# Four VectorE copies of turned rows, one behind each turn instead of four together

## The chip, the cores and the metric

One core of a Trainium2 chip runs the kernel. The metric is the device time of one execution in microseconds (us).

## The reference

A graph network of three layers over 6250 nodes of 256 values and 200,000 edges is followed by a feed-forward layer that only the best half of the nodes go through.

```python
# graph part: h = x W; sum over edges with norm dinv[src] * dinv[dst]; + b; relu in layers one and two
x = x + gnn(layernorm(x), W1, b1, W2, b2, W3, b3, edge_index)
xn = layernorm(x)
weights = xn @ wr + br
sel = xn[top k - 1 nodes by weight]          # 3124 rows
y = (gelu(sel @ w1 + b1) @ w2 + b2) * weight of the row
out = x + xn, and y added on the chosen rows
```

## The kernel before

**Tiles and units.** The nodes are 49 tiles of 128 rows. For each layer and each target tile TensorE sums products of an adjacency block (or, for the last tiles, of a one-hot block and rows gathered by an indirect transfer) with the rows of the layer, 512 columns wide. Each such matmul is a unit `u`; there are 5749 (`UNITS`), in one order over all three layers. Every other engine's program is a list of pieces of work hung on numbers of units: `upto` on VectorE walks through the units and issues what is due at each. The number is a place in the engine's own program order, not a time: an engine that is behind simply does the piece later. All engines work their lists strictly in order, and wait on semaphores.

**The end of layer three.** The units that matter here are the last 54. On TensorE they are the last dense tile (number 146 in the order of sums), with the gathered tile 145 interleaved until unit UNITS-31. VectorE has, in this order: `own_rows(145)` at UNITS-35; `sum_tile(145)`, `add_x`, `spread_of_tile` and `spread_of_group(7)` at UNITS-30; `rooted_group(7)` at UNITS-26 (it needs a square root that ScalarE makes from `spread_of_group`); `norm_tile` for tiles 45, 46 and 47 at UNITS-24, -18 and -12; `sum_tile(146)` and what follows it at UNITS, when the last dense sum is complete. `norm_tile` is four profiled entries, on L1108, L1109 and L1110 (two).

**The first rows of the feed-forward layer.** The choice of the first 13 slots of 128 chosen rows is made while layer three still runs. GpSimd has fetched the rows of slots 0 to 3 by then. TensorE turns them (two 128x128 transposes each, `turn(s)`, L1474) at units UNITS-28, -22, -16 and -10, six units apart. All four turns write the same half bank of PSUM, `pw[1][:, 1, 0:D]`. VectorE copies each out with `settle(s)` (L1196) into `xt`. So `turn(s)` for s = 1, 2, 3 first waits for the copy of s-1:

```python
if turned_before[s] >= 0:
    pe.wait_ge(x_s, turned_before[s] + 1)
```

`settle(s)` in turn waits for `x_t >= s + 1`, which `turn(s)` raises. In the kernel before, all four copies stand at UNITS-6 (`ROWS_SETTLE_AT`), behind `norm_tile` of tile 47. The semaphores allow this order: copy 0 lets turn 1 go, and so on.

**What follows the last unit.** `hidden(0)`, the first product of the feed-forward layer, waits for all four copies. GpSimd waits for the last dense sum, then fetches slots 4 to 12; `turn(4)`, inside `hidden(0)`, waits for the first of these. SyncE waits for the same sum to load `w2`, and stores the normalised tiles of groups 7 and 8 after it. A second choice (slots 13 to 24) is made from counts interleaved with the products.

Of the kernel before, what the change touches and what calls it, by code (L numbers as in the profile page):

```python
# [223 lines left out]
UNITS = len(UNIT)  # L224
# [25 lines left out]
def blocks_of():  # L250
    out = []
    for first, n in ((0, FIRST_SLOTS), (FIRST_SLOTS, SLOTS - FIRST_SLOTS)):
        blocks = -(-n // BLOCK)
        cuts = [first + -(-n * i // blocks) for i in range(blocks + 1)]
        out += [range(a, b) for a, b in zip(cuts, cuts[1:])]
    return out


BLOCKS = blocks_of()
# [5 lines left out]
TIES_AT = COUNT_AT[-1] + COUNT_SPACE  # L265
LISTING_AT = TIES_AT + 55
ROWS_TURN_AT = [UNITS - 28 + 6 * s for s in range(len(BLOCKS[0]))]
ROWS_SETTLE_AT = UNITS - 6
NORM_AT = [SUM_AT[2 * TILES + NORM_FROM[g + 1] - 1] if g != EARLY_GROUPS else
           max(SUM_AT[2 * TILES + NORM_FROM[g + 1] - 1], LISTING_AT + 3) for g in range(len(NORMS))]  # L270
TURN_AT = [u + 12 for u in SUM_AT]
# [239 lines left out]
def graph(nc, ctx, space, gathered_in, ones, route, small, smalli, b1_sb, br_b, x, x_turned, dst_rows, dst_over, dst_last, edges, gw, gb, wr, br, w1, b1, w2, b2, pair_dram, out):  # L511
# [258 lines left out]
    def width(s):  # L770
        return P if s < SLOTS - 1 else LAST_SLOT
# [7 lines left out]
    with nc.Block() as block:  # L779
        @block.vector  # L780
        def _(dve):
# [233 lines left out]
            def own_rows(q):  # L1015
                l, t = q // TILES, Q[q]
                f, own = unfactor[:, l, t:t + 1], SPARSE_NO[q]
                dve.wait_ge(e_scaled, q + 1)
                dve.scalar_tensor_tensor(ep[:, q % 2], hh[l][:, t, 0:D], f, ep[:, q % 2], ALU.mult, ALU.add).then_inc(own_added, 1)
                dve.wait_ge(own_added, 2 * own + 1)  # L1020
                dve.scalar_tensor_tensor(ep[:, q % 2], hh[l][:, t, D:2 * D], f, ep[:, q % 2], ALU.mult, ALU.add).then_inc(own_added, 1)

            def sum_tile(q):
                l, t = q // TILES, Q[q]
                if IS_DENSE[q]:
                    dve.wait_ge(agg_d, DENSE_NO[q] + 1)
                else:
                    dve.wait_ge(g_used, SPARSE_STEP[q] + steps_gathered(t))
                if IS_DENSE[q]:
                    dve.wait_ge(e_scaled, q + 1)  # L1030
                else:
                    dve.wait_ge(own_added, 2 * SPARSE_NO[q] + 2)
                if l < 2:
                    if q >= 2:
                        dve.wait_ge(turned_s, q - 1)
                    tile = u_sb[:, q % 2]
                else:
                    tile = nodes[:, t]
                f = unfactor[:, l, t:t + 1]
                dve.scalar_tensor_tensor(tile, bank(q)[:, 0:D], f, ep[:, q % 2], ALU.mult, ALU.add).then_inc(part_sum, 1)  # L1040
                dve.wait_ge(part_sum, q + 1)
                dve.scalar_tensor_tensor(tile, bank(q)[:, D:2 * D], f, tile, ALU.mult, ALU.add).then_inc(summed, 1)  # L1042
# [33 lines left out]
            def add_x(q):  # L1076
                t = Q[q]
                dve.wait_ge(summed, q + 1)
                dve.wait_ge(xa_in[q % 2], 16 * ((q - 2 * TILES) // 2 + 1))
                dve.tensor_tensor(nodes[:, t], nodes[:, t], x_again[:, q % 2], ALU.add).then_inc(x_added, 1)  # L1080
                dve.wait_ge(x_added, q - 2 * TILES + 1)
                if q == 2 * TILES:
                    dve.wait_ge(later_in, 80)
                chained(dve.tensor_tensor(nodes[:, t], nodes[:, t], b3_b, ALU.add))

            def spread_of_tile(k):
                (g, i), t = NORM_TILE[k], Q[2 * TILES + k]
                chained(dve.bn_stats(stats[:, i, :], nodes[:, t]))
                chained(dve.bn_aggr(aggr[:, g % 2, i, :], stats[:, i, :]))

            def spread_of_group(g):
                n = NORMS[g]
                chained(dve.tensor_scalar(rstd_x[:, g % 2, 0:n], aggr[:, g % 2, 0:n, 1], EPS, None, ALU.add))
                steps[f"spread {g}"] = done_x["n"]

            def rooted_group(g):
                n = NORMS[g]
                dve.wait_ge(root_s, g + 1)
                chained(dve.reciprocal(rstd_x[:, g % 2, 0:n], rstd_x[:, g % 2, 0:n]))

            def norm_tile(k):
                (g, i), t = NORM_TILE[k], Q[2 * TILES + k]
                if i == 0 and 0 < g <= EARLY_GROUPS:
                    dve.wait_ge(pairs_out, 48 * NORM_FROM[g])
                elif i == 0 and g == EARLY_GROUPS + 1:
                    dve.wait_ge(turned_s, 2 * TILES)
                to = xn_of(g, i)
                chained(dve.tensor_scalar(to, nodes[:, t], aggr[:, g % 2, i, 0:1], rstd_x[:, g % 2, i:i + 1], ALU.subtract, ALU.mult))  # L1108
                dve.tensor_tensor(nodes[:, t], nodes[:, t], to, ALU.add).then_inc(norm_s, 1)  # L1109
                dve.scalar_tensor_tensor(x_junk, to, 1.0, wr_b, ALU.mult, ALU.mult, accum_out=route[:, t:t + 1]).then_inc(stat_s, 1)  # L1110
                done_x["n"] += 1

            def begin_choice(ph):
                dve.wait_ge(stat_s, done_x["n"])
                v = choices[ph]
                part, flags, score, real = v["part"], v["flags"], v["score"], v["real"]
                if ph == 0:
                    dve.wait_ge(s_c, len(ROUNDS) + 5)
                    done(dve.tensor_scalar(real, token[:], float(N), None, ALU.is_lt))
                    for a, b in LATE_RUNS:  # L1120
                        done(dve.memset(real[:, a:b], 0.0))
                else:
                    done(dve.scalar_tensor_tensor(real, token[:], float(N), chosen[:], ALU.is_lt, ALU.subtract))
                done(dve.tensor_scalar(v["zeros"][:, 0:TILES], real, -1.0, 3.4e38, ALU.add, ALU.mult))
                done(dve.scalar_tensor_tensor(score, route[:], br_b[:], real, ALU.add, ALU.mult))
                done(dve.tensor_tensor(score, score, v["zeros"][:, 0:TILES], ALU.add))
                noted(dve.memset(v["zeros"], 0.0))
                dve.tensor_scalar(flags[:, 0], score, 0.0, 0.0, ALU.is_ge, ALU.add, accum_out=part[:, 0:1]).then_inc(s_part, 1)
# [62 lines left out]
            def settle(s):  # L1191
                (c, i), n = BLOCK_OF[s], width(s)
                if s == FIRST_SLOTS:
                    dve.wait_ge(pairs_late, 48 * (TILES - EARLY))
                dve.wait_ge(x_t, s + 1)
                dve.tensor_copy(xt[c][:, :, i * P:i * P + n],  # L1196
                                turned[s].rearrange("p (k n) -> p k n", k=HALVES)[:, :, 0:n]).then_inc(x_s, 1)
# [33 lines left out]
            def upto(limit):  # L1231
                for u in range(at["u"] + 1, limit + 1):
                    for q in OWNS.get(u, ()):
                        own_rows(q)
                    for q in SUMS.get(u, ()):
                        sum_tile(q)
                        if q >= 2 * TILES:
                            add_x(q)
                            spread_of_tile(q - 2 * TILES)
                    for g in NORMS_OF.get(u, ()):  # L1240
                        spread_of_group(g)
                    for g in ROOTED_OF.get(u, ()):
                        rooted_group(g)
                    for k in NORM_TILES_OF.get(u, ()):
                        norm_tile(k)
                        if k == EARLY - 1:
                            begin_choice(0)
                    for r in COUNTS_OF.get(u - 1, ()):
                        after_count(0, r)
                    if u == TIES_AT + 1:  # L1250
                        spread(0)
                    if u == LISTING_AT + 1:
                        take_list(0)
                    if u == ROWS_SETTLE_AT:
                        for s in BLOCKS[0]:
                            settle(s)
                    for q in LOWS.get(u, ()):
                        low_tile(q)
                    if u == MEASURE_AT:
                        measure()  # L1260
                    for n in SPOTS.get(u, ()):
                        spot_steps(n)
                at["u"] = max(at["u"], limit)
# [45 lines left out]
            while j < NPAIR:  # L1309
                one_hots(j)  # L1310
                if j >= LAG:
                    upto(DUE[j - LAG])
                j += 1
# [913 lines left out]
```

## Time and profile before

| | us |
|---|---|
| three timed runs | 1885.58, 1889.63, 1892.42 |
| their median | 1889.63 |
| the profiled execution, its own time | 1889.29 |
| span of the profiled execution | 1887.5 |

The mean granted TensorE clock of the profiled execution is 0.979 of full speed. The profile shows start and duration of every instruction on each engine, and, by semaphore events, which instruction ended each wait. Full speed is 2.4 GHz, a granted clock of 0.50 is 1.2 GHz.

### The profile page before, as it was taken

How to read it: one execution, taken by the hardware profiler on the slowest of the kernel's cores; microseconds unless marked ns; L12 is line 12 of the kernel's file. 1: busy time of each engine (PE TensorE's matmuls, PEld its weight loads, DVE VectorE, ACT ScalarE, POOL GpSimd, SP SyncE). 2: the span in 40 equal slices, each digit the busy share in tenths (PEclk: the TensorE clock that was granted, in tenths of full speed). 3: DMA queues.
4: the chain of work that ended last, by engine and by line, in shares of the span. 5: the costliest groups of instructions: out<-in, count | busy, mean ns of one | idle time of the engine just before them, and what ended most of it. 6: DMA issues, size and time to landing. Idle time of an engine off the chain costs nothing.

```text
span 1887.5 us, 28189 instructions
## 1 busy us (share of the span) xinstructions
PE 1811.5 (96%) x10117; PEld 1063.0 (56%) x10117; DVE 1073.0 (57%) x2897; ACT 508.8 (27%) x1040; POOL 1103.8 (58%) x1198
## 2 busy tenths in 40 slices
PE   7878999999999999999999999999999999989898
PEld 6764666666665556555555555544444444437655
DVE  7778999878876667522222222215455556866422
ACT  6737333444444445211111111100000000012021
POOL 6421666566565665267777777727777777721411
PEclk9869999999999999999999999999999999999999
DMA  9617556666756555677777776748887888761200
GB/s 315 220 40 263 184 189 212 218 216 223 243 185 206 185 199 198 237 252 235 234 237 246 252 237 235 235 165 283 312 306 274 314 301 291 243 195 48 86 13 22
DMA packets 170639, 403.36 MB, mean 214 GB/s; under 512 B 29611, under 2 KB 122721, under 8 KB 157832
## 3 DMA queue, kind: packets, MB, share of 16 engines
q1 hardware_dynamic: 119856, 263.42, 39.1%
q0 software_dynamic: 50592, 138.13, 23.3%
q8 instruction: 84, 1.38, 0.3%
q14 instruction: 51, 0.42, 0.1%
q10 hardware_dynamic: 56, 0.03, 0.0%
HBM read 282.57 MB, written 118.89 MB: 213 GB/s over the span
## 4 chain that ended last, share of the span: by engine, by line
PE 86%; DVE 8%; ACT 2%; issue 1%; DMA 1%; POOL 1%; POOLq 0%; DVEq 0%; another core or an unknown queue 0%; ACTq 0%
PE ag L1393 30%; PE pw L1393 21%; PE ag L1402 10%; PE pw L1365 7%; PE pw L1487 3%; PE both L1419 2%; PE pw L1419 2%; PE ag L1500 2%; PE pw L1500 2%; PE ag L1487 1%; ACT space_ring L1739 1%; PE both L1411 1%; DVE space_tables L1001 1%; PE both L1351 1%; DVE space_tables L997 1%
## 5 line engine op out<-in xcount | busy, mean ns | idle before, releaser
L1998 POOL DMA_INDIRECT space_rows<-row_dram,src_s x947 | 962.1, 1016 | 396.5 <-issue 199.9
L1393 PE MATMUL ag<-space_a,space_ring 128*128 128x512 f16 x2107 | 622.6, 380 | 6.7 <-DVE space_work L1042 5.8
L1402 PE MATMUL ag<-space_rows,hots 128*128 128x512 f16 x947 | 359.0, 379 | 6.3 <-DVE space_b L1042 5.8
L1365 PE MATMUL pw<-space_tables 128*128 128x147 f16 (+1 forms) x2022 | 323.7, 243 | 13.3 <-ACT space_ring L1739 10.0
L1365 PEld LDWEIGHTS pw<-space_tables 128*128 128x128 f16 x2022 | 227.2, 115 | 189.2 <-ACT space_ring L1739 21.9
L1739 ACT ACTIVATE space_ring<-pw 128x784 f16<-128x784 f32 (+1 forms) x257 | 219.2, 857 | 238.5 <-PE pw L1365 230.6
L1001 DVE TENSOR_TENSOR space_tables<-iota_two,space_tables 128x588 f16<-128x588 f16 (+1 forms) x506 | 255.8, 505 | 0.0
L1393 PEld LDWEIGHTS ag<-space_a,space_ring 128*128 128x128 f16 x2107 | 197.2, 97 | 99.2 <-DVE space_work L1042 6.0
L997 DVE TENSOR_TENSOR space_tables<-iota_many,space_tables 128x512 f16<-128x512 f16 x506 | 211.3, 418 | 24.8 <-PE pw L1365 23.6
L1393 PE MATMUL pw<-space_b,space_ring 128*128 128x512 f16 x735 | 189.3, 379 | 0.0
L1393 PE MATMUL pw<-space_a,space_ring 128*128 128x512 f16 x686 | 168.7, 381 | 0.0
L1749 ACT ACTIVATE space_work<-space_work,per_node 128x256 f32<-128x256 f32 x147 | 73.8, 503 | 328.5 <-DMA space_work<-extra 328.5
L1402 PEld LDWEIGHTS ag<-space_rows,hots 128*128 128x128 f16 x947 | 107.1, 113 | 82.6 <-DVE space_b L1042 7.5
L1047 DVE SCALAR_TENSOR_TENSOR space_a<-pw,per_node,space_a 128x256 f16<-128x256 f32 x49 | 23.7, 484 | 209.0 <-ACT space_a L1763 209.0
L1757 ACT ACTIVATE space_work<-both,gb_sb 128x128 f32<-128x128 f32 x196 | 61.2, 364 | 250.6 <-PE both L1411 250.6
L1393 PEld LDWEIGHTS pw<-space_b,space_ring 128*128 128x128 f16 x735 | 71.8, 98 | 78.4
L1393 PE MATMUL ag<-space_b,space_ring 128*128 128x512 f16 x441 | 115.1, 379 | 0.0
L1393 PEld LDWEIGHTS pw<-space_a,space_ring 128*128 128x128 f16 x686 | 67.6, 99 | 78.8 <-issue 1.7
L1054 DVE TENSOR_TENSOR hots<-iota_many,key_s 128x512 f16<-128x512 f16 x238 | 106.4, 459 | 1.2
L1040 DVE SCALAR_TENSOR_TENSOR space_work<-ag,per_node,space_work 128x256 f32<-128x256 f32 x78 | 37.5, 481 | 81.2 <-PE ag L1393 56.1
L1393 PE MATMUL pw<-space_a,space_tables 128*128 128x512 f16 x294 | 77.7, 388 | 0.0
L1040 DVE SCALAR_TENSOR_TENSOR space_b<-pw,per_node,space_work 128x256 f32<-128x256 f32 x20 | 9.6, 482 | 111.4 <-PE pw L1393 78.1
(423 smaller groups left out, 1927.7 us busy)
## 6 DMA issues: line engine op xcount, KB each, us to landing
space_ring<-adj SPq DMA_DIRECT2D x48, 1568.0 KB, 7.7
adj<-space_ring SPq DMA_DIRECT2D x34, 1568.0 KB, 6.1
space_tables<-adj SPq DMA_DIRECT2D x17, 1568.0 KB, 7.7
space_work<-extra SPq DMA_DIRECT2D x147, 128.0 KB
space_rows<-row_dram,src_s POOLq DMA_INDIRECT x947, 4.0
extra<-space_tables SPq DMA_DIRECT2D x14, 896.0 KB, 6.4
space_b<-in_x_turned SPq DMA_DIRECT2D x7, 896.0 KB, 13.1
space_a<-in_x SPq DMA_DIRECT2D x7, 896.0 KB, 7.6
```

Of the source, the lines that this page charges most:

```text
L997: dve.tensor_tensor(olo[:, r], iota_many[:], slo[:, 2 * j:2 * j + 4].unsqueeze(1).broadcast_to([P, P, 4]), ALU.is_equal)
L1001: dve.tensor_tensor(ohi[:, r, :, 0:n], iota_two[:, 0:n].unsqueeze(1).broadcast_to([P, 2, n, 2]), keys.unsqueeze(2).broadcast_to([P, 2, n, ...
L1054: dve.tensor_tensor(hots_area[:, n % (HOTS // 4)], iota_many[:], key_s[:, s:s + 4].unsqueeze(1).broadcast_to([P, P, 4]), ALU.is_equal).the ...
L1365: pe.matmul(pw[v % 2][:, half, at_c:at_c + n], olo[:, j % RING // 2, :, j % 2 * 2 + i], ohi[:, j % RING // 2, j % 2, 0:n, i], start=s == F ...
L1393: mm = pe.matmul(bank(q), a[:, k, :], hh[l][:, k, :], start=i == 0, stop=i == TILES - 1)
L1402: pe.matmul(bank(q), hots_area[:, hot_at, :, g - SPOT_GROUPS[SPOT_GROUP_OF[g]][0]], slots[g % GR], start=i == 1, stop=i == n).then_inc(g_u ...
L1419: mm = pe.matmul(ph[l - 1], fresh[:, q % 2, f, :], gw_sb[:, l, f, :], start=f == 0, stop=f == HALVES - 1)
L1487: mm = pe.matmul(bank_of(hidden_banks[h % 3])[:, 0:n], w1_sb[:, k, m * P:(m + 1) * P], xt[c][:, k, 0:n], start=k == 0, stop=k == HALVES - 1)
L1500: mm = pe.matmul(bank_of(out_banks[s % 2])[0:n, 0:D], hid[c % 2][:, m, i * P:i * P + n], w2_sb[:, m, :], start=m == 0, stop=m == HM - 1)
L1739: act.activation(target[:, :, d:d + n].rearrange("p s (h d) -> p s h d", h=2), pw[v % 2][:, :, 0:n // 2 * TILES].rearrange("p h (d s) -> p ...
L1749: act.activation(ep[:, q % 2], ep[:, q % 2], ACT.Copy, scale=unfactor[:, l, t:t + 1]).then_inc(e_scaled, 1)
L1998: pool.indirect_dma_start(slots[g % GR], None, row_dram[STEP_LAYER[g]], bass.IndirectOffsetOnAxis(src_s[:, s:s + 1], 0)).then_inc(g_in[g % ...
```

## The change

The four copies no longer stand together at UNITS-6. Copy s stands one unit behind turn s: at UNITS-27, -21, -15 and -9. In VectorE's program copy 0 thus follows `spread_of_group(7)` and precedes `rooted_group(7)`; copies 1, 2 and 3 each follow one of the three `norm_tile` calls (45, 46, 47). Nothing else moves.

```diff
-ROWS_SETTLE_AT = UNITS - 6
+ROWS_SETTLE_AT = {u + 1: s for s, u in enumerate(ROWS_TURN_AT)}
...
-                    if u == ROWS_SETTLE_AT:
-                        for s in BLOCKS[0]:
-                            settle(s)
+                    if u in ROWS_SETTLE_AT:
+                        settle(ROWS_SETTLE_AT[u])
```

## Rows read from the trace of the kernel before

**Rows 1.** The page: its span, and the last chain by engine.
```profile
span 1887.5 us, 28189 instructions
...
PE 86%; DVE 8%; ACT 2%; issue 1%; DMA 1%; POOL 1%; POOLq 0%; DVEq 0%; another core or an unknown queue 0%; ACTq 0%
```

**Rows 2.** Chain of waits, 1670 to 1700 us: start, us, what.
```profile
1679.32 0.35 DVE space_b L1196
...
1679.80 0.66 PE pw L1474 x2
...
1688.25 6.90 DMA space_a<-pair_dram,list_i
...
1695.19 0.44 PE pw L1474 x2
```

**Rows 3.** Waits of TensorE, 1669 to 1700 us: total, times, longest.
```profile
PE pw L1474 <- DVE space_b L1196: 6.2, 1, 6.2
```

**Rows 4.** Timeline of TensorE, from 1672 us: start, us, instructions, idle before.
```profile
1672.14 1.46 PE L1393 MATMUL pw<-space_a,space_tables 128*128 128x512 f16 x6
1679.80 0.66 PE L1474 MATMUL pw<-ident,space_b 128*128 128x128 f32 x2 [6.20 <-DVE space_b L1196]
1680.25 2.77 PE L1393 MATMUL pw<-space_a,space_tables 128*128 128x512 f16 x6
...
1685.43 0.38 PE L1474 MATMUL pw<-ident,space_b 128*128 128x128 f32 x2
1685.65 2.32 PE L1393 MATMUL pw<-space_a,space_tables 128*128 128x512 f16 x10
1687.81 1.88 PE L1487 MATMUL ag<-space_b,space_ring 128*128 128x512 f32 x4
```

**Rows 5.** Timeline of VectorE, from 1671 us.
```profile
1675.12 0.17 DVE L1093 TENSOR_SCALAR rstd_x<-aggr 128x3 f32<-128x3 f32 x1
1675.63 0.18 DVE L1099 RECIPROCAL rstd_x<-rstd_x 128x3 f32<-128x3 f32 x1 [0.34 <-ACT rstd_x L1767]
1675.84 0.41 DVE L1108 TENSOR_SCALAR space_work<-space_b,aggr,rstd_x 128x256 f32<-128x256 f32 x1
...
1676.98 0.41 DVE L1108 TENSOR_SCALAR space_work<-space_b,aggr,rstd_x 128x256 f32<-128x256 f32 x1
...
1679.23 0.42 DVE L1196 COPY space_b<-pw 128x256 f32<-128x256 f32 x1
...
1685.85 0.42 DVE L1196 COPY space_b<-pw 128x256 f32<-128x256 f32 x1 [1.94 <-PE pw L1474]
1688.01 0.48 DVE L1040 SCALAR_TENSOR_TENSOR space_b<-pw,per_node,space_work 128x256 f32<-128x256 f32 x1 [1.73 <-PE pw L1393]
```

**Rows 6.** Windows around the stall; the clock is third from the end.
```profile
1673.60:1679.80 6.20, 0.00 (x0) 0.03 (x1) 5.44 (x19) 0.60 (x2) 0.00 (x0) 0.87 0.80 265
1679.80:1685.00 5.20, 5.20 (x15) 2.40 (x16) 0.85 (x2) 0.00 (x0) 0.00 (x0) 0.50 0.14 48
1685.20:1687.80 2.60, 2.60 (x14) 1.42 (x13) 0.42 (x1) 0.00 (x0) 0.00 (x0) 1.00 0.00 0
```

**Rows 7.** Windows at two shorter stalls of TensorE, and behind them.
```profile
1549.17:1551.72 2.55, 0.01 (x1) 0.00 (x0) 2.44 (x8) 0.51 (x1) 1.94 (x3) 1.00 0.65 215
...
1552.00:1555.30 3.30, 3.30 (x9) 1.20 (x8) 3.09 (x10) 0.51 (x1) 2.15 (x3) 0.50 0.66 188
...
1653.10:1654.50 1.40, 0.01 (x1) 0.00 (x0) 1.23 (x4) 0.00 (x0) 0.00 (x0) 1.00 0.46 85
1654.50:1656.00 1.50, 1.49 (x17) 0.92 (x18) 1.40 (x4) 0.00 (x0) 0.00 (x0) 1.00 0.30 98
```

**Rows 8.** SyncE's last store of group 6, then its load of w2.
```profile
1679.27 0.45 SPq L2160 DMA_DIRECT2D out<-space_b  x1
1688.01 0.38 SPq L2187 DMA_DIRECT2D space_tables<-in_L_ffn_w  x1
```

**Rows 9.** Transfers from 1681 to 1688 us.
```profile
DMA packets 0, 0.00 MB, mean 0 GB/s; under 512 B 0, under 2 KB 0, under 8 KB 0
```

## The prediction

> **What bounds the kernel now.** I read the page first: on the chain that ended last TensorE has 86% and VectorE 8% of the span [rows 1]. So a microsecond taken from TensorE's work or from a stall in it counts in full, unless something else is late behind it. Next I read the chain of waits around the changed place. There the chain leaves TensorE for VectorE and comes back through one copy of turned rows: the copy on L1196, then the turn on L1474, after that units and turns on TensorE alone, and from the last unit the fetch of slots 4 to 12, which `turn(4)` waits for [rows 2]. The list of waits gives the size: TensorE stood still 6.2 us, once, for L1196 [rows 3]. The reader is to see that this is `turn(1)` waiting for copy 0.
>
> The timelines say why. TensorE made turn 0 and six units, the last of which began near 1673.2 (the group of six starts at 1672.14 and lasts 1.46) and it idles from 1673.60 to 1679.80 [rows 4]. VectorE, in those same microseconds, was not waiting for TensorE: it was late with older work, `sum_tile(145)` and the three `norm_tile`, and reached copy 0 at 1679.23 [rows 5]. The windows show a second cost. TensorE's granted clock averages 0.87 over the stall and is 0.50 from 1679.80 to 1685.00; it is 1.00 again from 1685.20 [rows 6].
>
> **What the change does, part by part.** No work is added or removed. Four copies of 0.42 us change places in VectorE's order; no transfer is issued by them. Nothing moves on SyncE, GpSimd or ScalarE.
>
> *Copy 0.* It now follows `spread_of_group(7)`, whose instruction runs from 1675.12 to 1675.29 [rows 5]. Turn 0 was done by then (the units behind it start at 1672.14, [rows 4]), so the copy needs no wait: start 1675.32, end 1675.74. From the end of the copy to the start of the released turn the trace has 0.15 us (1679.23 + 0.42 = 1679.65, turn at 1679.80, [rows 4, 5]). So turn 1 starts at 1675.89 instead of 1679.80. The stall goes from 6.20 to 2.29 us: 3.91 us gained. It is not gone; what is late now is `sum_tile(145)` in front of the copy, which the change doesn't touch.
>
> *What stands behind copy 0 on VectorE.* `rooted_group(7)` waits 0.34 us for ScalarE's square root [rows 5], which becomes ready at about 1675.6. The copy lies in this gap and overruns it by about 0.15: the reciprocal starts at 1675.78 instead of 1675.63, and tile 45's normalisation at 1675.99 instead of 1675.84. If this cover were gone, the copy would cost the full 0.42, also without effect on the end (below).
>
> *Copies 1 to 3.* One `norm_tile` takes 1.14 us (1675.84 to 1676.98, [rows 5]). A turn at full clock takes 0.22 until the next unit starts, and its data is ready for the copy after 0.42 (1685.43, 1685.65, 1685.85, [rows 4, 5]). Ten units at full clock take 2.16 us (1685.65 to 1687.81), so one is 0.216 and six are 1.30 [rows 4]. Then:
>
> - VectorE: tile 45 until 1677.13, copy 1 until 1677.55. Turn 1's data is there from 1676.31. TensorE: turn 1 at 1675.89, six units from 1676.11, ready for turn 2 at 1677.41. It gets it at 1677.55 + 0.15 = 1677.70: a new stall of 0.29.
> - VectorE: tile 46 until 1678.69, copy 2 until 1679.11. TensorE: turn 2 at 1677.70, six units until 1679.22, turn 3 released at 1679.26: 0.04 of stall.
> - VectorE: tile 47 until 1680.25, copy 3 until 1680.67. TensorE: turn 3 at 1679.26, ten units from 1679.48, all issued at 1681.64.
>
> The first product of the feed-forward layer follows at 1681.64 instead of 1687.81: **6.2 us earlier**. Of these 3.9 come from the first stall. The rest is the clock: from turn 1 to this point the kernel before takes 8.01 us (1679.80 to 1687.81), full clock with no stall would take 3 x 0.22 + 22 x 0.216 = 5.41, so half clock cost it 2.6; the new stalls of 0.33 come off, which leaves 2.3.
>
> This second term hangs on the clock staying up through a stall of 2.3 us, which the trace doesn't show at exactly that length. It shows two near it: after a stall of 2.55 us (ended at 1551.72) the clock was 0.50 for 3.3 us, after one of 1.40 us (ended at 1654.50) it stayed 1.00 [rows 7]. 2.29 lies nearer to the one that cost. But what stood in the stall of 6.2 us was still at 1.00 for most of it (an average of 0.87 of it at the two levels 1.00 and 0.50 is 1.6 us at 0.50, so it fell some 4.6 us after the stall began), so a fall doesn't come at a fixed delay, and 2.55 need not be a bound. I take the clock to stay up, as somewhat the likelier, and keep the fall as a rival.
>
> The Trainium skill, TensorE: Matmul & The Clock Gate, section A second HAM failure mode, says that TensorE idling briefly but often between groups of matmuls makes its clock swing between the two levels. By that rule the three stalls that are left (2.3, 0.3 and 0.04) would cost a part of the clock's term; the stall at 1551.72 agrees, the one at 1654.50 doesn't.
>
> *Behind the last unit.* Does it all shift? VectorE is free at 1680.67, and `sum_tile(146)` begins 0.20 after the last unit (1688.01 after 1687.81, [rows 4, 5]), now at 1681.84: 1.2 us of room, so the later tiles 45 to 47 cost nothing. `hidden(0)` needs copy 3, at 1680.67 plus 0.15: in time. GpSimd's fetch of slot 4 started 0.44 after the last unit and landed after 6.90 us [rows 2]; it is released by the same sum, so it starts at about 1682.1. SyncE's queue: its last store of group 6 was issued at 1679.27, `w2` at 1688.01 [rows 8], now at about 1681.8, 2.1 us behind that store, so the queue is free. No packet moves between 1681 and 1688 [rows 9], so the stores have drained by 1681.0, and the fetch still meets only the same `w2` load and the stores behind it as before. From there on everything is released by TensorE's own progress, so all of it is 6.2 us earlier.
>
> **The sum.** 3.91 + 2.60 - 0.33 = 6.2 us. Against the profiled execution's own 1889.29 that gives 1883.1. The median of the runs shown is 0.34 above it, so I forecast **1883.4 us**.
>
> Bounds. The first stall's term is set by VectorE's order and is 3.9 in either direction within 0.2. The clock's term: at 1552 a fall left 3.3 us at half clock behind the stall [rows 7], a loss of 1.7, against 2.6 here. If an average execution of the kernel before loses 1.7 at this place and not 2.6, the gain is 5.3, or 1884.3. If the new kernel loses 1.7 of its own, 4.5. If both hold, 3.6. More than 6.5 would need a saving that these rows don't have.
>
> **The rivals.**
>
> *The clock falls all the same.* Speaks for it: the stall at 1551.72. Against: the one at 1654.50. Price 3.3 us at half clock, 1.7: gain 4.5, time 1885.1, and 1886.0 with the lower bound above.
>
> *VectorE waits in its turn.* A copy now stands at the head of VectorE's list and waits for a turn, with a normalisation behind it. The Trainium skill, TensorE: Matmul & The Clock Gate, section Architectural detail, says VectorE's queue is strictly first in, first out. It bites if VectorE is ahead of TensorE. Here it is 3 us behind at copy 0 and 0.8 behind at copy 1 (1677.13 against 1676.31). At half clock six units take 2.6 instead of 1.3 us, and VectorE would wait some 0.5 us at copies 2 and 3; the 1.2 us of room at the end hold that. Price at most 1 us with the fall of the clock: gain 3.5, time 1886.1.
>
> *The gain is taken back by transfers, no change.* The fetch for `turn(4)` starts 1.1 us after the last store has drained. If in other executions the stores drain later, the fetch meets them. `turn(4)` starts as the fetch lands [rows 2], so each microsecond of landing counts. At a landing of 13.1 instead of 6.9 us the gain is zero: 1889.6.
>
> *Slower.* The same mechanism beyond that point: the fetch would have to land more than 6.2 us later than now, and for 0.3% another 5.7 us, 18.8 in all, for a time of 1895.3. Against it: seven microseconds without a packet in front of the old start [rows 9] and 1.1 in front of the new one.
>
> *The change doesn't do what it says.* VectorE is behind, so copy 0 could be as late as ever. That is excluded by the order: three `norm_tile` of 1.14 us plus the reciprocal no longer stand before it.
>
> **How the numbers follow.** The forecast (clock stays up) has 0.60, the falling clock alone or with VectorE's waits 0.30, no change 0.07, slower 0.03. Within 0.3%, 5.7 us here, a measurement of this kernel can't be told from no change, and the forecast is only 0.5 us beyond it. Of the forecast's 0.60 I give 0.48 to gains above 5.7 and the rest to its lower part (5.3 and run-to-run scatter). All of the second case lies within 0.3%. So faster 0.50 (the falling clock with scatter adds 0.02), same 0.46, slower 0.04. Three runs of before spread from -4.1 to +2.8 around their median, and half of that is fair for a new median. The range reaches from 1881.2 (forecast less 2.2) to 1887.2 (the second case's 1886.1 plus 1.1); it leaves out no change and slower. The forecast's own range is 1881.2 to 1885.2.
>
> **What the profile after would show.** TensorE's wait for L1196 at the first of these turns at about 2.3 us instead of 6.2, then one of 0.3 and one near zero. L1196 four times, each behind L1093 or L1110, with no wait for TensorE. From the first turn behind the stall to the first product of the feed-forward layer 5.7 us instead of 8.0. Granted clock 1.00 in that stretch. The fetch of slot 4 at 6.9 us, and the same 199.7 us from the first product to the end of the span (1687.81 to 1887.5), give or take the clock falls elsewhere. The prediction is wrong if the stall stays above 3 us, if the clock in the stretch is 0.50, if L1196 waits for L1474, or if the fetch of slot 4 takes above 8 us.

## The result and the profile after

The changed kernel takes 1883.57 us (median of 12 runs, 1880.42 to 1888.65), the kernel before 1889.62 (12 runs). The ratio is 0.9968, with a 95% interval of 0.9959 to 0.9977: 6.1 us less, between 4.3 and 7.8. The forecast was 6.2 us less and 1883.4.

The chain of waits of the changed kernel at the same place (it has one line fewer, so L1473 is the turn, L1392 the unit, L1486 the first product of the feed-forward layer; L1196 is still the copy):

```profile
1674.62 0.44 DVE space_b L1196
...
1675.19 0.41 PE pw L1473 x2
1675.60 1.29 PE pw L1392 x6
1676.90 0.37 PE pw L1473 x2
1677.27 1.29 PE pw L1392 x6
1678.57 0.22 PE pw L1473 x2
1678.78 2.17 PE pw L1392 x10
...
1681.21 7.07 DMA space_a<-pair_dram,list_i
...
1688.32 0.44 PE pw L1473 x2
```

The chain enters TensorE through copy 0 now, not behind three normalised tiles, and stays there: two groups of six units take 1.29 us each. In the timeline of TensorE the one long stall is 2.30 us instead of 6.20 [rows 4]:

```profile
1671.21 0.38 PE L1473 MATMUL pw<-ident,space_b 128*128 128x128 f32 x2
1671.43 1.46 PE L1392 MATMUL pw<-space_a,space_tables 128*128 128x512 f16 x6
1675.19 0.41 PE L1473 MATMUL pw<-ident,space_b 128*128 128x128 f32 x2 [2.30 <-DVE space_b L1196]
...
1676.86 0.41 PE L1473 MATMUL pw<-ident,space_b 128*128 128x128 f32 x2
...
1680.78 1.88 PE L1486 MATMUL ag<-space_b,space_ring 128*128 128x512 f32 x4
```

From the release of turn 1 to the first product it is 5.59 us (1675.19 to 1680.78), against 8.01 before [rows 4]. VectorE's timeline shows where the copies stand, the columns being start, us, engine and line:

```profile
1674.41 0.17 DVE L1093 TENSOR_SCALAR rstd_x<-aggr 128x3 f32<-128x3 f32 x1
1674.62 0.42 DVE L1196 COPY space_b<-pw 128x256 f32<-128x256 f32 x1
1674.96 0.17 DVE L1099 RECIPROCAL rstd_x<-rstd_x 128x3 f32<-128x3 f32 x1
1675.16 0.41 DVE L1108 TENSOR_SCALAR space_work<-space_b,aggr,rstd_x 128x256 f32<-128x256 f32 x1
...
1676.29 0.42 DVE L1196 COPY space_b<-pw 128x256 f32<-128x256 f32 x1
...
1677.76 0.42 DVE L1196 COPY space_b<-pw 128x256 f32<-128x256 f32 x1
...
1679.22 0.42 DVE L1196 COPY space_b<-pw 128x256 f32<-128x256 f32 x1
1680.98 0.48 DVE L1040 SCALAR_TENSOR_TENSOR space_b<-pw,per_node,space_work 128x256 f32<-128x256 f32 x1 [1.34 <-PE pw L1392]
```

No copy shows a wait, and the last sum still waits 1.34 us for TensorE: VectorE has its room. Windows over the stall and the stretch behind it (clock third from the end):

```profile
1672.89:1675.19 2.30, 0.00 (x0) 0.03 (x1) 2.09 (x8) 0.57 (x2) 0.00 (x0) 1.00 0.79 262
1675.19:1680.78 5.59, 5.59 (x29) 2.88 (x29) 4.34 (x15) 0.03 (x1) 0.00 (x0) 1.00 0.70 231
```

The clock is 1.00 in both; before it was 0.50 behind the stall [rows 6].

The sum over the two profiled executions, from the start of turn 0 on (it is the last thing the change can't touch): turn 0 to the first product took 15.89 us before (turn 0 starts 0.22 ahead of the units at 1672.14, [rows 4]) and takes 9.57. That is 6.32 less. The spans differ by only 5.7. Of the rest, turn 0 itself came 0.71 earlier (1671.21 against 1671.92), and from the first product to the end of the span it is 1.33 us more (201.02 against 199.69). The last has a cause in both traces. TensorE stands still twice in the feed-forward layer, for 2.8 and 1.9 us, and the clock falls there. The low stretch was over by 1760.4 in the kernel before, 3.4 us after the stall ended; in the changed kernel it lasted longer. First the kernel before, then the changed one:

```profile
1757.00:1760.00 3.00, 2.95 (x5) 1.74 (x6) 0.00 (x0) 0.00 (x0) 0.97 (x1) 0.50 0.24 87
1760.40:1764.00 3.60, 3.60 (x57) 2.73 (x56) 0.85 (x5) 0.78 (x2) 0.31 (x1) 1.00 0.00 0
```

```profile
1749.20:1755.60 6.40, 5.39 (x11) 2.78 (x12) 0.92 (x3) 0.58 (x1) 1.66 (x2) 0.50 0.12 41
1756.20:1760.20 4.00, 4.00 (x43) 2.81 (x41) 2.29 (x11) 0.90 (x3) 1.93 (x2) 1.00 0.10 20
```

Whether the change makes the longer stretch likelier is open. From the first product to the end the four traces of the changed kernel have 201.0, 199.9, 200.8 and 200.9 us, the two of the kernel before 199.7 and 199.8. So a changed kernel can do without the loss, but three of four had it and neither trace of before did. Against the change as its cause speaks the run with the stall filled (below): there the copies stand as before, and it has 200.9.

### The profile page after: what moved, and what is told of

The parts are those of the page before. It is cut to its first block, busy times and chain, and to the rows that moved or that the text cites. A ratio compares the mean times of both kernels' runs of the same rounds, so it can differ in the third digit from the quotient of the medians.

```text
span 1881.8 us, 28189 instructions
## 1 busy us (share of the span) xinstructions
PE 1808.5 (96%) x10117; PEld 1063.3 (57%) x10117; DVE 1072.8 (57%) x2897; ACT 508.9 (27%) x1040; POOL 1107.7 (59%) x1198
## 4 chain that ended last, share of the span: by engine, by line
PE 85%; DVE 9%; ACT 2%; issue 1%; POOL 1%; DMA 1%; POOLq 0%; DVEq 0%; another core or an unknown queue 0%; ACTq 0%
PE ag L1392 29%; PE pw L1392 21%; PE ag L1401 10%; PE pw L1364 7%; PE pw L1486 3%; PE both L1418 2%; PE pw L1418 2%; PE ag L1499 2%; PE pw L1499 2%; PE ag L1486 1%; ACT space_ring L1738 1%; PE both L1410 1%; DVE space_tables L1001 1%; DVE space_tables L997 1%; PE both L1350 1%
## 5 line engine op out<-in xcount | busy, mean ns | idle before, releaser
L1392 PE MATMUL ag<-space_a,space_ring 128*128 128x512 f16 x2107 | 621.6, 379 | 6.6 <-DVE space_work L1042 5.7
L1392 PEld LDWEIGHTS ag<-space_a,space_ring 128*128 128x128 f16 x2107 | 196.9, 97 | 98.0 <-DVE space_work L1042 5.9
L1392 PE MATMUL pw<-space_b,space_ring 128*128 128x512 f16 x735 | 189.3, 379 | 0.0
L1392 PE MATMUL pw<-space_a,space_ring 128*128 128x512 f16 x686 | 167.2, 379 | 0.0
L1392 PEld LDWEIGHTS pw<-space_b,space_ring 128*128 128x128 f16 x735 | 71.9, 98 | 78.5
L1392 PE MATMUL ag<-space_b,space_ring 128*128 128x512 f16 x441 | 115.1, 379 | 0.0
L1392 PEld LDWEIGHTS pw<-space_a,space_ring 128*128 128x128 f16 x686 | 67.2, 98 | 77.9
L1392 PE MATMUL pw<-space_a,space_tables 128*128 128x512 f16 x294 | 75.5, 379 | 0.0
L2028 POOL DMA_INDIRECT out<-space_a,list_i x16 | 15.8, 987 | 94.8 <-DVE space_a L1211 94.5
```

Source lines behind the costliest of these rows:

```text
L1392: mm = pe.matmul(bank(q), a[:, k, :], hh[l][:, k, :], start=i == 0, stop=i == TILES - 1)
```

## The experiments

Executions of one kernel differ by 5 to 13 us, so a microsecond can't be told by time. Each experiment is read twice: by its time against the kernel before measured beside it, and in its trace by two stretches that begin at turn 0, so that what comes earlier on TensorE doesn't count in them. The two kernels without a ratio were run once, for the trace.

| run | turn 0 to first product, us | turn 0 to turn 4, us | ratio to before, 95% |
|---|---|---|---|
| kernel before | 15.89 | 23.27 | |
| changed kernel | 9.57 | 17.11 | 0.9959 to 0.9977 |
| copy 0 alone moved | 11.83 | 19.33 | 0.9967 to 0.9989 |
| all four early | 11.06 | 19.93 | 0.9971 to 0.9996 |
| stall filled | 13.31 | 20.83 | 0.9983 to 1.0004 |
| changed kernel, second | 9.58 | 17.21 | 0.9945 to 0.9972 |
| two banks | 8.52 | 15.51 | 0.9951 to 0.9977 |
| a place earlier | 8.24 | 15.75 | 0.9950 to 0.9975 |
| both | 7.25 | 15.09 | 0.9944 to 0.9970 |
| kernel before, again | 15.91 | 23.38 | |
| changed kernel, third | 9.58 | 17.03 | 0.9966 to 0.9990 |
| both, again | 7.25 | 15.09 | 0.9945 to 0.9971 |
| changed kernel, fourth | 9.58 | 16.98 | |

My theory was that the gain has two parts: 3.9 us of stall, because copy 0 no longer stands behind three normalised tiles, and 2.4 us of clock, because the clock doesn't fall in the shorter stall. The rivals were that the place of copy 0 is all that counts; that the clock is no separate cost; and that VectorE's lateness behind the copies costs, or doesn't.

**Copy 0 alone moved.**

```diff
-ROWS_SETTLE_AT = {u + 1: s for s, u in enumerate(ROWS_TURN_AT)}
+ROWS_SETTLE_AT = {UNITS - 27: (0,), UNITS - 6: (1, 2, 3)}
...
-                    if u in ROWS_SETTLE_AT:
-                        settle(ROWS_SETTLE_AT[u])
+                    for s in ROWS_SETTLE_AT.get(u, ()):
+                        settle(s)
```

> Copy 0 stands one unit behind its turn, as in the changed kernel; copies 1, 2 and 3 stand together at UNITS-6, as before. I count the stretch from the start of TensorE's stall at turn 1 to the first product of the feed-forward layer: 14.2 us in the kernel before, 7.9 in the changed one. My theory (each copy that stands behind the normalised tiles stalls the turn after it, and long stalls lower the clock): turn 1 waits 2.3 us, turn 2 waits until VectorE has done three normalised tiles, another 2.3 to 2.6 us; the stretch is 10.1 us with the clock up and some 11.8 if it falls after the second stall, so the time is 1885.5 to 1887.2. Rival (the release of turn 1 is all that counts, the other three places do nothing): the stretch stays at 7.9 and the time at 1883.5.

The time was 1888.45 us against 1891.34 for before, 2.9 less by the medians and 4.2 by the ratio. (The expected times count from a kernel before of 1889.6, so they mean 2.4 to 4.1 less.) TensorE's timeline:

```profile
1679.16 0.62 PE L1473 MATMUL pw<-ident,space_b 128*128 128x128 f32 x2 [2.29 <-DVE space_b L1196]
1679.57 2.77 PE L1392 MATMUL pw<-space_a,space_tables 128*128 128x512 f16 x6
1683.09 0.42 PE L1473 MATMUL pw<-ident,space_b 128*128 128x128 f32 x2 [0.75 <-DVE space_b L1196]
...
1687.02 1.88 PE L1486 MATMUL ag<-space_b,space_ring 128*128 128x512 f32 x4
```

The release of turn 1 is not all: turn 2 now waits for copy 1, and the first product comes 2.3 us later than in the changed kernel. The stretch from the start of the stall (1676.87, 10.15 us) is the 10.1 of the expectation. The details were off: the clock fell already behind the first stall (six units took 2.77 us), and the units at half clock ran while TensorE would have stood waiting for copy 1, so that only 0.75 of a second stall was left and the fall cost nothing here: copy 1 started at 1682.53, right behind the third normalised tile and without a wait.

**All four early.** The same edit with `{UNITS - 27: (0, 1, 2, 3)}`.

> All four copies stand together, but at UNITS-27, ahead of the normalised tiles. TensorE then waits 2.3 us at turn 1 and no more, so the stretch from the stall to the first product is 7.6 to 7.9 us, as in the changed kernel. VectorE waits at copies 1, 2 and 3 for their turns, 1.3 us or so each time, with the three normalised tiles behind them, and the last sum starts about 1.8 us later than the last unit allows. My theory (VectorE's lateness counts once it exceeds the 1.2 us of room): TensorE waits longer for the first gelu, and the time is 1.6 us above the changed kernel's, 1885.1. Rival (what stands behind on VectorE is off the path): same as the changed kernel, 1883.5.

The time was 1887.23 us, 2.6 above that of the changed kernel measured beside it (1884.59), where 1.6 was expected. The intervals of the two ratios just overlap, so this rests on the trace. TensorE waited at turn 1 alone, but the clock fell behind it, and VectorE came late to the last sum. VectorE, then TensorE:

```profile
1679.94 0.42 DVE L1196 COPY space_b<-pw 128x256 f32<-128x256 f32 x1 [1.09 <-PE pw L1473]
...
1683.87 0.48 DVE L1040 SCALAR_TENSOR_TENSOR space_b<-pw,per_node,space_work 128x256 f32<-128x256 f32 x1
```

```profile
1674.81 0.66 PE L1473 MATMUL pw<-ident,space_b 128*128 128x128 f32 x2 [2.30 <-DVE space_b L1196]
1675.26 2.76 PE L1392 MATMUL pw<-space_a,space_tables 128*128 128x512 f16 x6
...
1681.89 1.88 PE L1486 MATMUL ag<-space_b,space_ring 128*128 128x512 f32 x4
...
1688.94 1.98 PE L1486 MATMUL ag<-space_b,space_ring 128*128 128x512 f32 x4 [1.73 <-ACT space_ring L1865]
```

The last sum begins 1.98 us after the last unit instead of 0.20. Its tile's square root is ScalarE's last work before the gelu (at 1686.68, then 1.28 us of loading the gelu's table), so TensorE's fourth product waits 1.73 us for the first gelu. From the first product to turn 4 it is 8.87 us, against 7.54 in the changed kernel: 1.3 us for VectorE's lateness, and from turn 0 to the first product 1.5 us for the clock (11.06 against 9.57). The rival that what stands behind the copies on VectorE is off the path fell.

**Stall filled.** The order of before, with filler matmuls in the stall. The fillers' results are not used.

```diff
                     for s in ROWS_TURNS.get(at["u"], ()):
+                        if s == 1:
+                            pe.wait_ge(summed, LAST_OF[4] + 1)
+                            a = tiles16[SLOT_OF[(DENSE_NO[3 * TILES - 1] - DENSE[0]) % 4]]
+                            for k in range(20):
+                                pe.matmul(bank_of(4), a[:, k, :], hh[2][:, k, :], start=True, stop=True, skip_group_check=True)
                         turn(s)
```

> The kernel before, with 20 matmuls of 512 columns added on TensorE in front of the wait of turn 1; their results go to a free bank of PSUM and are not used. VectorE's order is that of before, so the copy that releases turn 1 comes no earlier. The fillers take 4.3 us of the 6.2 us of stall. My theory (2.4 to 2.6 us of the gain are the clock that fell in the stall): the granted clock stays at 1.00, the part from the release of turn 1 to the first product takes 5.4 to 5.6 us instead of 8.0, and the time is 2.4 us below before, 1887.2. Rival (the clock was no separate cost; TensorE comes back slowly from any such wait): 8.0 us again and 1889.6.

The windows of its trace, over the fillers, what is left of the stall, and the stretch behind it:

```profile
1674.06:1678.54 4.48, 4.47 (x21) 1.86 (x19) 3.86 (x14) 0.60 (x2) 0.00 (x0) 1.00 0.81 268
1678.54:1680.42 1.88, 0.00 (x1) 0.03 (x1) 1.70 (x7) 0.00 (x0) 0.00 (x0) 1.00 0.80 264
1680.42:1685.80 5.38, 5.38 (x28) 2.96 (x29) 1.28 (x3) 0.00 (x0) 0.00 (x0) 1.00 0.15 50
```

The clock stays up, and release to first product takes 5.43 us (1680.42 to 1685.85) instead of 8.01, with VectorE's order untouched. So in the trace the clock is a cost of its own, of 2.6 us. The time, 1890.0 against 1891.34, is 1.3 less with an interval from 3.2 less to 0.8 more: it holds the 2.4 expected and it holds zero.

**The changed kernel again.**

> The changed kernel once more, for a second trace and a time from the same chip as the three above. Expected: 1883.6 us, TensorE waiting 2.3 us at turn 1, 0.1 at turn 2, none at turn 3, and the stretch from the stall to the first product 7.9 us with the clock at 1.00. If the clock falls after the 2.3 us stall in this execution, 9.6 us. Rival (the first trace was lucky): the clock is down at turn 1 here.

1884.59 us, ratio 0.9959. The stall was 2.31 us, the clock up, the stretch from the stall 7.9 us, as expected.

**Two banks.** Turn 1 no longer waits for copy 0.

```diff
-    turned = [pw[1][:, 1, 0:D] if s in BLOCKS[0] or s % 2 == 0 else ag[1][:, 0:D] for s in range(SLOTS)]
-    turned_before = [...]
+    turned = [pw[1][:, 1, 0:D] if s % 2 == 0 else ag[1][:, 0:D] for s in range(SLOTS)]
+    turned_before = [max(s - 2, -1) for s in range(SLOTS)]
```

> The changed kernel, with turns 1 and 3 written to another bank of PSUM (the one that odd slots use later), so that each turn waits only for the copy of the turn but one before it. Turn 1 then waits for nothing. My theory (what is left of the stall is turn 1 waiting for VectorE to get through the sum of tile 145): TensorE stops only at turn 2, for 0.8 us, and at turn 3 for 0.1; the last unit ends 1.5 us earlier than in the changed kernel. Copy 3 stays where it was on VectorE, so the first product waits for it and gains 1.0. The clock cannot fall in so short a stall. Time 1.0 to 1.8 us below the changed kernel's, -7.5 to -8.5 against before. Rival (the rest of the stall is bound otherwise, by VectorE's list up to the last copy): same as the changed kernel, -6.

The stall moved to turn 2 and is 0.79 us. The first product starts 0.31 us late, 0.10 behind the end of copy 3 (1676.37 + 0.42, product at 1676.89); the profile names no releaser there, and I read it as copy 3. Turn 0 to the first product is 1.05 us shorter than in the changed kernel, to turn 4 it is 1.6. That is the forecast. The time, 1882.45 against 1890.54, is 8.1 less by the medians and 6.8 by the ratio, which doesn't part it from the changed kernel.

**Each copy a place earlier**, one bank.

```diff
-ROWS_SETTLE_AT = {u + 1: s for s, u in enumerate(ROWS_TURN_AT)}
+ROWS_SETTLE_AT = {UNITS - 31: 0, UNITS - 27: 1, UNITS - 21: 2, UNITS - 15: 3}
```

> The changed kernel with one bank, but each copy one place earlier in VectorE's list: copy 0 ahead of the sum of tile 145, copy 1 where copy 0 was, copies 2 and 3 behind tiles 45 and 46. My theory: turn 1 doesn't wait, turn 2 waits 1.1 us for copy 1, turn 3 0.1 to 0.2; the stretch from the end of the six units behind turn 0 to the first product is 6.7 us instead of 7.9, VectorE has its copies done in time, and the time is 1.2 us below the changed kernel's, or 2 with the clock falls it avoids: -7.2 to -8 against before. Rival (VectorE would wait for its turns here, being no longer behind): VectorE stands still at a copy and the time is that of the changed kernel or above.

Turn 1 doesn't wait, turn 2 waits 0.97 us, turn 3 about 0.1:

```profile
1672.20 0.38 PE L1473 MATMUL pw<-ident,space_b 128*128 128x128 f32 x2
...
1674.85 0.41 PE L1473 MATMUL pw<-ident,space_b 128*128 128x128 f32 x2 [0.97 <-DVE space_b L1196]
...
1678.93 1.88 PE L1486 MATMUL ag<-space_b,space_ring 128*128 128x512 f32 x4
```

What was left of the stall was the sum of tile 145 in front of copy 0. The stretch is 1.33 us shorter than in the changed kernel, 1.2 was expected, and no copy waits for its turn, so the rival fell in the trace. The time was 1882.90 us, 7.6 below before by the medians and 7.2 by the ratio, as expected, and again not parted from the changed kernel.

**Both.**

> Both: two banks, and each copy one place earlier. TensorE should not wait at any of the four turns: from the end of the six units behind turn 0 to the first product 5.4 us instead of 7.9. VectorE then is the later one: it ends tile 47 about 1.0 us after the last unit, so the last sum and the first gelu move up by only 1.5 us. Time 1.5 to 2.5 below the changed kernel, with the avoided clock falls up to 3: -7.5 to -9 against before. Rival (VectorE's list is the bound): no better than either change alone.

TensorE waits at none of the four turns. Turn 0 to the first product is 7.25 us, 2.3 less than in the changed kernel. VectorE is the later one now, and the fourth product waits 0.63 us for the gelu, so that turn 4 is 2.0 us earlier; of that, 0.4 us is more than two banks alone give (15.09 against 15.51). The time was 1882.94 us, 7.6 less than before by the medians and 8.1 by the ratio. That is as expected, but it is also the time of either change alone (1882.45 and 1882.90), so by time the rival stands.

**The kernel before again.**

> The kernel before, once more for its trace. My theory of the clock's share: the stall at turn 1 is 6.2 us again, the clock falls in it again, and the part from the release of turn 1 to the first product takes between 7.0 and 8.0 us (5.4 at full clock), because the moment at which the clock comes back varies. Rival (the fall was a chance of one execution): 5.4 to 5.6 us.

Stall 6.20 us, clock 0.50 behind it, 8.04 us from release to first product (1678.45 to 1686.49): 0.04 above the range that I had given, and far from the rival's 5.6. In both traces of before the clock cost 2.6 us.

**The changed kernel a third time, both changes again, the changed kernel a fourth time.**

> The changed kernel a third time, for its trace and beside the next run. In four traces so far TensorE stood 2.3 us at turn 1; the clock fell behind it in two (copy 0 alone moved, all four early) and stayed in two (the changed kernel twice). Theory: it is a matter of the moment, not of the kernel, so the changed kernel shows it too, in about half of its executions; where it does, the stretch from turn 0 to the first product is 11.1 to 11.3 us instead of 9.6. Rival (the changed kernel never shows it): 9.6 us each time. Time 0.9965 of before.

> Two banks and each copy one place earlier, again, beside the changed kernel. From turn 0 to turn 4 its trace took 15.1 us, the changed kernel's two 17.1 and 17.2. Theory: 2.0 us less again, and the time 2 to 3 us below the changed kernel of the same call. Rival (what is saved there is lost later): the same time.

> The changed kernel, one more look for the clock at turn 1. Theory: about even odds that the clock falls behind the stall of 2.3 us, and 11.1 to 11.3 us from turn 0 to the first product if it does, 9.6 if not. Rival (the changed kernel never shows it): 9.6.

The changed kernel's stall was 2.32 us both times and the clock stayed up both times: 9.58 us. My even odds were a miss as far as these traces go. In four traces of the changed kernel the clock never fell behind this stall; in the two other kernels with the same stall, 2.29 and 2.30 us, it did. Whether it is the kernel or the moment can be read at another place, the stall near 1550 [rows 7]; see the last section. Both changes again gave the same 7.25 and 15.09 us. In time they came to 1881.37 us against 1887.04 for the changed kernel and 1890.47 for before. That is 5.7 below the changed kernel by the medians and 3.8 by the ratios, where 2 to 3 was expected; the two intervals (0.9945 to 0.9971 and 0.9966 to 0.9990) overlap. So up to turn 4 both changes together are the fastest version by the traces, 2.0 us ahead of the changed kernel; that the whole time is shorter is likely and not shown.

## Why the prediction was right

*The first stall.* Predicted: 6.20 to 2.29 us, a gain of 3.91. Measured: 2.30, and 2.30 to 2.32 in all four traces. Copy 0 starts 0.21 after L1093, as worked out. The step "what is late now is the sum of tile 145" was tested by putting the copy ahead of it, and by a second bank; both took the stall at turn 1 away.

*Copies 1 to 3.* Predicted: stalls of 0.29 and 0.04. Measured: 0.12 (six units of 0.216 from 1675.44 end at 1676.74, turn 2 starts at 1676.86) and none. The term was mis-sized by 0.2 us, because I let VectorE's next instruction wait for the copy's end, 0.42 after its start. In the trace the next one starts after 0.34 (1674.62 to 1674.96, 1676.29 to 1676.63).

*The clock.* Predicted: it stays up, 2.6 us saved. Measured: it stays up in four traces of four, and the filled stall shows the 2.6 by themselves. I gave a fall about 0.3; the two experiments in which it came (after 2.29 and 2.30 us) show that the chance was real. So this term was a bet that came out, and not a reading. Its price where nothing hid it was 1.5 us (one run), where I had put 1.7. The stalls that end at 1551.72 and 1654.50 [rows 7] could not settle it: the first of them left the clock at 1.00 in another trace of the same kernel (last section). Of 31 timed executions of the changed kernel four were profiled, so how many of the others paid that price is not known.

*Behind the last unit.* Predicted: everything shifts. The fetch for slot 4 started 0.43 after the last unit and landed after 7.07 us (6.90 before), and turn 4 waited 0.25 for it. The stores of group 6 had drained before: the last packet of them moves before 1680.1, 1 us ahead of the fetch. The room of VectorE was forecast at 1.2 us and is 1.34. The run with all four early shows what it is worth: 1.8 us of lateness cost 1.3.

*The rivals.* VectorE waiting in its turn did not happen in the changed kernel, where every copy found its turn done; it did in the run with all four early. The gain taken back by transfers did not happen. The changed profile's other difference is 201.0 us from the first product to the end, where the prediction had the same 199.7. These 1.33 us are a longer low clock at a later stall, which the prediction had only as "give or take the clock falls elsewhere".

*Size.* 6.3 us at the place, 6.1 by the ratio, 6.2 forecast. At the place it is 3.90 of stall and 2.42 of clock and small stalls (8.01 less 5.59), against 3.91 and 2.27 forecast. That the whole time agrees within 0.1 us is in part luck: its interval is 4.3 to 7.8, and in the profiled execution 1.33 us of the 6.32 were lost again later. The repeats gave 0.9959 and 0.9978; their intervals overlap with that of the first and all exclude no change.

## What to carry to other kernels

When an engine waits for another, look at what stands in the other's list ahead of the release, not at the release itself: here a copy of 0.42 us held TensorE for 6.2 us, and 3.9 of them were three tiles of work that nobody needed yet and that stood before it. Put the short instruction that frees a buffer ahead of long work whose result is due later, and leave the long work enough room: with all four copies in front, VectorE spent its room waiting, and TensorE paid for it at the gelu. Then price a stall of TensorE twice, once for its length and once for the clock behind it, and read small changes in a stretch that begins at a fixed instruction, since the whole time of an execution scatters by more than they bring.

## What the runs showed of the hardware

The clock term is not a function of the stall alone. TensorE stood 2.29 to 2.32 us in six traces at the same instruction with the same work before it, and the clock then fell to 0.50 in two of them and stayed at 1.00 in four. In the stall of 6.2 us it fell both times. Behind the shorter stalls of the other runs here (0.75, 0.79, 0.97 and 1.88 us) it was 1.00. It can also be free: at half clock the six units behind turn 1 took 2.77 instead of 1.46 us by their group, but the next copy was not due earlier anyway.

At the stall near 1550 it is the moment and not the kernel. Up to there all versions run the same program. The stall is there in all 13 traces, with 2.33 to 2.56 us, and the clock was 0.50 for some 3.3 us behind it in nine of them and stayed at 1.00 in four. The kernel before has both: 0.50 in [rows 7], after 2.55 us, and 1.00 in its second trace, after 2.35:

```profile
1549.72:1552.07 2.35, 0.00 (x0) 0.00 (x1) 2.24 (x8) 0.51 (x1) 1.10 (x2) 1.00 0.78 250
1552.35:1555.65 3.30, 3.30 (x17) 1.58 (x16) 3.09 (x11) 0.51 (x1) 2.29 (x3) 1.00 0.42 123
```

The changed kernel has both too: 1.00 after 2.43 us in its first trace, 0.50 after 2.53 to 2.56 in the other three. Nor is it the length: it fell after 2.33 us (both changes together) and not after 2.38 (stall filled). That the same holds at turn 1 is argued from this, since six traces there don't show it, and what decides in an execution is open.

The scatter of whole executions comes mostly from before turn 0. In the traces turn 0 starts anywhere from 1668.37 to 1677.72 us, though nothing before it differs between the kernels; from turn 0 to the first product the repeats agree within 0.02 us.
